# Layer norm split over ScalarE and VectorE, packed weights, and two weight loads moved, in an attention and feed-forward layer

## What was changed

Even tiles are still scaled on VectorE, odd ones on ScalarE as x * (1/std) + (-mean/std), for which VectorE works out the second coefficient. Weights of the first stage are packed on the host so that each partition's row is one piece in memory. Loads of the key and value weights are moved from the key rope of slab 3 to that of slab 5, and those of the last three pieces of the query weights from slab 5 to slab 7. SyncE fetches the first feed-forward and the output weights in head 14 rather than 15, and the output projection starts behind two more hidden tiles.

```diff
-            hold = {"kvd": 0.0, "wqr": 0.0, "rest": read.get(("kr", 3, 0))}.get(name, 0.0)
+            hold = {"kvd": 0.0, "wqr": 0.0, "rest": read.get(("kr", 5, 0))}.get(name, 0.0)
...
+        if t < len(stats) and t % 2 == 0:
+            offer("dve", known(std.get(t), end.get(("tr", t - 5)) if t >= 5 else 0.0), 0, "scale", t)
+        elif t < len(stats):
+            offer("act", known(coef.get(t), end.get(("tr", t - 5)) if t >= 5 else 0.0), 0, "scale", t)
+        t = 2 * len(coef) + 1
         if t < len(stats):
-            offer("dve", known(std.get(t), end.get(("tr", t - 5)) if t >= 5 else 0.0), 0, "scale", t)
+            offer("dve", std.get(t), 0, "coef", t)
...
-            WQ = sb(p, "wq_sb", [128, 8, 1024], BF16)
+            WQ = sb(p, "wq_sb", [128, 4, 8, 256], BF16)
...
+    def scaled(e, t):
+
+        e.wait_ge((s_lne, s_lno)[t % 2], t // 2 + 1)
...
             if t >= 5:
-                e.wait_ge(s_ln, t - 4)
+                scaled(e, t - 5)
             load_x(t)
...
-            if h == H - 1:
+            if h == H - 2:
                 e.wait_ge(s_wf, 288)
                 e.wait_ge(s_kev, len(COPIED))
                 for fc in range(6):
...
-            e.dma_start(out=dst[:, 0:n, :], in_=src.rearrange("(k p) c -> p k c", p=128)
+            e.dma_start(out=dst[:, 0:n, :].rearrange("p k c -> p (k c)"), in_=src
                         ).then_inc(landed, 16)
...
-            e.dma_start(out=WQ[:, :, 256 * i:256 * i + 256],
-                        in_=wqd[:, 256 * i:256 * i + 256].rearrange("(k p) c -> p k c", p=128)
-                        ).then_inc(s_wqt[i], 16)
+            e.dma_start(out=WQ[:, i, :, :].rearrange("p k c -> p (k c)"),
+                        in_=wqd[128 * i:128 * i + 128, :]).then_inc(s_wqt[i], 16)
...
-            if what == "read" and PSTEPS[i] == ("kr", 5, 0):
-                e.wait_ge(s_pd, read_by_dve("kr", 5, 0))
+            if what == "read" and PSTEPS[i] == ("kr", 7, 0):
+                e.wait_ge(s_pd, read_by_dve("kr", 7, 0))
                 for piece in range(1, 4):
                     load_wq(piece)
-            if what == "read" and PSTEPS[i] == ("kr", 3, 0):
+            if what == "read" and PSTEPS[i] == ("kr", 5, 0):
                 load_w(wku, wkud, 2, s_wkt)
...
-        for n in range(4, 164):
+        for n in range(4, 166):
             if n < 128:
                 hidden(n // 32, n % 32)
-            if 4 <= n < 36:
-                heads_out(n - 4)
-            elif n >= 36:
-                second((n - 36) // 32, (n - 36) % 32)
+            if 6 <= n < 38:
+                heads_out(n - 6)
+            elif n >= 38:
+                second((n - 38) // 32, (n - 38) % 32)
...
+        def scale(t):
+
+            e.wait_ge(s_cf, t // 2 + 1)
+            if t >= 5:
+                e.wait_ge(s_pmm, step("tr", t - 5))
+            e.activation(xnt[:, t % 5, :], xtile[:, t % 5, :], AF.Identity,
+                         bias=mv[:, t % 5, 4:5], scale=mv[:, t % 5, 3:4]).then_inc(s_lno, 1)
...
+        def ln_coef(t):
+
+            e.wait_ge(s_std, t + 1)
+            m = mv[:, t % 5, :]
+            after(e.reciprocal(m[:, 3:4], m[:, 2:3]))
+            e.scalar_tensor_tensor(m[:, 4:5], m[:, 0:1], -1.0, m[:, 3:4], ALU.mult, ALU.mult
+                                   ).then_inc(s_cf, 1)
...
+    def packed(a, pieces=1):
+
+        a = np.asarray(a, dtype=np.float32)
+        k, c = a.shape[0] // 128, a.shape[1] // pieces
+        return f32(a.reshape(k, 128, pieces, c).transpose(2, 1, 0, 3).reshape(pieces * 128, k * c))
```

More of the change, by code:

```diff
@@ L70, in projection_orders @@
     loaded = turn = done_slab = done_block = 0
-    x, w, stats, std, scale, at, end, read = {}, {}, {}, {}, {}, {}, {}, {}
+    x, w, stats, std, coef, scale, at, end, read = {}, {}, {}, {}, {}, {}, {}, {}, {}
     def known(*times):
@@ L145, in projection_orders @@
         elif engine == "dve":
-            took = {"stats": 1.6, "scale": 1.05}.get(what[0]) or (2.3 if what[1][0] == "kr" else 4.4)
+            took = {"stats": 1.6, "scale": 1.05, "coef": 0.4}.get(what[0]) or (2.3 if what[1][0] == "kr" else 4.4)
             free[engine] = now + took
@@ L153, in projection_orders @@
                 dve.append(what)
+            elif what[0] == "coef":
+                coef[what[1]] = now + took
+                dve.append(what)
             else:
@@ L159, in projection_orders @@
         elif engine == "act":
-            took = 0.3 if what[0] == "std" else 1.1 if what[1][0] == "tr" else 0.66
+            took = (0.3 if what[0] == "std" else 1.25 if what[0] == "scale"
+                    else 1.1 if what[1][0] == "tr" else 0.66)
             free[engine] = now + took
@@ L163, in projection_orders @@
                 std[what[1]] = now + took
+                act.append(what)
+            elif what[0] == "scale":
+                scale[what[1]] = now + took
                 act.append(what)
@@ L449, in build_program @@
     xbd, xtd = din("xb", [T, E]), din("xt", [E, 2048])
-    wqd, wqrd, wkrd = din("wq", [E, E]), din("wqr", [E, 512]), din("wkr", [E, 64])
-    wkvdd, wkud, wvud = din("wkvd", [E, 256]), din("wku", [256, E]), din("wvu", [256, E])
+    wqd, wqrd, wkrd = din("wq", [512, 2048]), din("wqr", [128, 4096]), din("wkr", [128, 512])
+    wkvdd, wkud, wvud = din("wkvd", [128, 2048]), din("wku", [128, 2048]), din("wvu", [128, 2048])
     wod, w1d, w2d = din("wo", [E, E]), din("w1", [FF, E]), din("w2", [FF, E])
@@ L471, in build_program @@
     s_tabk = [sem(f"tabk{i}") for i in range(3)]
-    s_ln, s_vh, s_pmm, s_pa, s_pd = sem("ln"), sem("vh"), sem("pmm"), sem("pa"), sem("pd")
+    s_vh, s_pmm, s_pa, s_pd = sem("vh"), sem("pmm"), sem("pa"), sem("pd")
     s_var, s_std, s_wqrt, s_wkt = sem("var"), sem("std"), sem("wqrt"), sem("wkt")
@@ L480, in build_program @@
     s_idb = sem("idb")
+    s_cf, s_lne, s_lno = sem("coef"), sem("ln_even"), sem("ln_odd")
     s_neg, s_ph = sem("neg"), sem("ph")
@@ L516, in build_program @@
             st = sb(p, "bnst", [128, 2, 2, 6], F32)
-            mv = sb(p, "bnmv", [128, 5, 4], F32)
+            mv = sb(p, "bnmv", [128, 5, 5], F32)
             SLAB = sb(p, "slab", [128, 3, 8, 256], BF16)
@@ L739, in load_wq @@
         def load_wq(i):
-            e.dma_start(out=WQ[:, :, 256 * i:256 * i + 256],
-                        in_=wqd[:, 256 * i:256 * i + 256].rearrange("(k p) c -> p k c", p=128)
-                        ).then_inc(s_wqt[i], 16)
+            e.dma_start(out=WQ[:, i, :, :].rearrange("p k c -> p (k c)"),
+                        in_=wqd[128 * i:128 * i + 128, :]).then_inc(s_wqt[i], 16)
         load_csk(3)
         load_csk(4)
-        e.wait_ge(s_ln, 19)
+        scaled(e, 18)
         load_wq(0)
@@ L874, in pe_program @@
             if kind == "tr":
-                e.wait_ge(s_ln, s + 1)
+                scaled(e, s)
                 for k in range(8):
@@ L893, in pe_program @@
                     if kind == "q":
-                        wt = WQ[:, dc, part * 128:(part + 1) * 128]
+                        wt = WQ[:, part // 2, dc, (part % 2) * 128:(part % 2) * 128 + 128]
                     else:
@@ L997, in stream @@
                 for dc in range(8):
-                    ins = e.matmul(bank, WQ[:, dc, pair * 128:(pair + 1) * 128],
+                    c = (pair % 2) * 128
+                    ins = e.matmul(bank, WQ[:, pair // 2, dc, c:c + 128],
                                    XNQ[:, dc, b * 512:(b + 1) * 512],
@@ L1116, in act_program @@
                 std(i)
+            elif what == "scale":
+                scale(i)
             else:
@@ L1247, in ln_scale @@
             e.tensor_scalar(xnt[:, t % 5, :], xtile[:, t % 5, :], mv[:, t % 5, 0:1],
-                            mv[:, t % 5, 3:4], ALU.subtract, ALU.mult).then_inc(s_ln, 1)
+                            mv[:, t % 5, 3:4], ALU.subtract, ALU.mult).then_inc(s_lne, 1)
+        def ln_coef(t):
[4 more added lines that the diff above has]
+                                   ).then_inc(s_cf, 1)
         def rope_k(n, s):
@@ L1287, in dve_program @@
                 ln_scale(i)
+            elif what == "coef":
+                ln_coef(i)
             elif PSTEPS[i][0] == "kr":
@@ L1447 @@
     base = {
-        "wq": f32(L0_attn_Wq),
-        "wqr": f32(wqr.transpose(0, 2, 1, 3).reshape(E, 512)),
-        "wkr": f32(np.concatenate([wkr, wkr[:, 16:32], wkr[:, 0:16]], axis=1)),
-        "wkvd": f32(L0_attn_Wkvd), "wku": f32(L0_attn_Wku), "wvu": f32(L0_attn_Wvu),
+        "wq": packed(L0_attn_Wq, 4),
+        "wqr": packed(wqr.transpose(0, 2, 1, 3).reshape(E, 512)),
+        "wkr": packed(np.concatenate([wkr, wkr[:, 16:32], wkr[:, 0:16]], axis=1)),
+        "wkvd": packed(L0_attn_Wkvd), "wku": packed(L0_attn_Wku),
+        "wvu": packed(L0_attn_Wvu),
         "wo": f32(L0_attn_Wo),
```

## The computation

```python
xn = _layernorm(x)                        # x: (4, 4096, 1024), no gain or bias
q_c, q_r = xn @ Wq, _rope(xn @ Wqr)       # 16 heads, 64 + 32 wide
latent = xn @ Wkvd                        # 256 wide
k_c, v = latent @ Wku, latent @ Wvu
k_r = _rope(xn @ Wkr)                     # one for all heads
attn = exp(scores - m) / (sum + C)        # causal
y = (attn @ v) @ Wo
h = pwlin_gelu(fix(xn @ w1 + b1))         # 4096 wide, rounded to 2**-8
x = x + y + fix(h @ w2 + b2)
```

## Where the time went without the edit

| what | value |
|---|---|
| time, median of 2 runs | 1515.23 us (1513.57 to 1516.88) |
| the profiled execution's own time, and its span | 1515.11 us, 1513.6 us |
| busy share of the span: TensorE, VectorE, ScalarE, GpSimd | 93%, 81%, 70%, 10% |
| first matmul behind the barrier of the first stage | at 165.93 us |
| busy from 40 to 60 us: TensorE, VectorE, ScalarE | 10.89, 16.66, 9.52 us |
| first hidden tile, in the chain of waits | at 962.64 us |

### One profiled run, no edit

How to read it: one execution, slowest core, us unless ns; L and a number is a source line. 1 busy time by engine, 2 the same in 40 slices (tenths; PEclk the granted TensorE clock), 3 DMA queues, 4 the chain that set the end, 5 groups by cost and what they waited for, 6 DMA issues and landing times.

```text
span 1513.6 us, 36330 instructions; the slowest of 8 cores (1501.9 to 1513.6 us)
## 1 busy us (share of the span) xinstructions
PE 1409.3 (93%) x11296; PEld 781.0 (52%) x11296; DVE 1229.6 (81%) x1555; ACT 1062.7 (70%) x1716; POOL 151.4 (10%) x316
## 2 busy tenths in 40 slices
PE   4489899999999999999999999889899999999997
PEld 3365354665656656566565665544344444444443
DVE  6868577899999999899998999248888988888851
ACT  3342344888888888888888888697678787878710
POOL 2030000000110001100000000002220000000011
PEclk9799999999999999999999999999999999999999
DMA  8594102215333143330201101337776656656574
GB/s 209 160 225 73 27 2 53 51 34 103 75 68 78 34 105 73 68 78 6 54 13 27 40 2 17 113 85 215 206 246 203 186 186 194 194 183 192 184 214 146
DMA packets 86022, 167.32 MB, mean 111 GB/s; under 512 B 28192, under 2 KB 34496, under 8 KB 85248
## 3 DMA queue, kind: packets, MB, share of 16 engines
q1 hardware_dynamic: 65344, 104.03, 23.1%
q0 software_dynamic: 20496, 60.96, 17.6%
HBM read 154.30 MB, written 35.65 MB: 125 GB/s over the span
## 4 chain that ended last, share of the span: by engine, by line
PE 77%; DVE 9%; DMA 7%; issue 5%; ACT 2%; POOL 1%; DVEq 0%; SPq 0%; ACTq 0%; POOLq 0%
PE ps L1012 16%; PE ps L927 16%; PE ps L1074 13%; PE ps L1030 11%; PE ps L974 8%; DMA xts<-xt 4%; PE ps L998 3%; PE ps L945 2%; PE ps L954 2%; DMA csk_sb<-csk 2%; PE ps L888 2%; DVE mx L1308 1%; PE ps L1015 1%; PE ps L932 1%; PE ps L877 1%
## 5 line engine op out<-in xcount | busy, mean ns | idle before, releaser
L1308 DVE TENSOR_REDUCE mx<-ps 128x1 f32<-128x1024 f32 (+3 forms) x640 | 641.5, 1058 | 59.8 <-PE ps L932 34.7
L1142 ACT ACTIVATE et<-ps 128x512 bf16<-128x512 f32 x1088 | 581.7, 601 | 131.4 <-PE ps L974 68.5
L1012 PE MATMUL ps<-qh,ka 115*128 115x512 bf16 (+3 forms) x1280 | 386.9, 347 | 5.0 <-ACT et L1142 2.7
L927 PE MATMUL ps<-ka,qh 112*128 112x512 bf16 (+1 forms) x1152 | 330.3, 366 | 2.4 <-DVE mx L1308 1.4
L974 PEld LDWEIGHTS ps<-va,et 128*128 128x128 bf16 x4352 | 214.8, 97 | 96.9 <-issue 22.9
L974 PE MATMUL ps<-va,et 128*128 128x65 bf16 x4352 | 246.6, 193 | 7.3 <-DVE ytok L1345 5.4
L1030 PE MATMUL ps<-xnTq,w1c 128*128 128x512 bf16 x1024 | 243.6, 381 | 4.5 <-DMA w1c<-w1bf 4.1
L1012 PEld LDWEIGHTS ps<-qh,ka 115*128 115x128 bf16 x1280 | 118.9, 97 | 97.2 <-issue 25.6
L1030 PEld LDWEIGHTS ps<-xnTq,w1c 128*128 128x128 bf16 x1024 | 100.2, 98 | 125.4 <-issue 6.4
L1178 ACT ACTIVATE t<-ps,b1t 128x512 f32<-128x512 f32 x128 | 86.7, 681 | 98.8 <-PE ps L1030 98.8
L1204 ACT ACTIVATE g<-t,biases 128x1024 f32<-128x1024 f32 x128 | 145.5, 1137 | 0.8 <-DVE hq L1379 0.6
(11 more groups left out here) (108 smaller groups left out, 1324.7 us busy)
## 6 DMA issues: line engine op xcount, KB each, us to landing
w1c<-w1bf SPq DMA_DIRECT2D x128, 256.0 KB, 3.4
w2c<-w2bf SPq DMA_DIRECT2D x128, 256.0 KB, 3.1
xtile<-xb SPq DMA_DIRECT2D x32, 512.0 KB, 5.7
w1bf<-w POOLq DMA_DIRECT2D x8, 1024.0 KB, 9.3
w2bf<-w POOLq DMA_DIRECT2D x8, 1024.0 KB, 9.7
xts<-xt POOLq DMA_DIRECT2D x32, 256.0 KB, 5.6
rsd<-os POOLq DMA_DIRECT2D x32, 256.0 KB, 4.0
rl<-rsd POOLq DMA_DIRECT2D x32, 256.0 KB, 4.3
```

The source lines that it names most:

```text
L927: ins = e.matmul(bank[:, m:m + wd], QH[0:112, hd % 3, oi * 128:(oi + 1) * 128], KA[0:112, hd % 4, at + m:at + m + wd], start=True, stop=no ...
L1012: ins = e.matmul(bank[:, at:at + w], KA[0:115, h % 4, kt * 128:(kt + 1) * 128], QH[0:115, h % 3, q0:q0 + w], start=True, stop=not own)
L1142: e.activation(weights(U)[:, 0:w], bank[:, 0:w], AF.Exp, scale=SCALE96).then_inc(s_ex, 1)
L1308: e.reduce_max(MX[:, oi, at:at + 1], slot(n)[:, 0:w], axis=AX.X).then_inc(s_mx, 1)
```

## On the chip

Run time went up by 35.2%.

The changed kernel took 2049.68 us (median of 11 runs), the kernel before 1516.08 us (median of 10): a ratio of 1.352, with a 95% interval of 1.347 to 1.356. It is 35% slower, where 1% faster was forecast.

The account below looks back on a forecast made before the run. It took the projection stage, where VectorE carries most of the chain of waits, and the attention to feed-forward seam as what matters. 5 + 4 + 4 + 2 = 15 us, from 1515 to 1500 us; predicted 1501 us, range 1489 to 1514.

Parts of the forecast that it names:

- the steady feed-forward loop is untouched: Steady attention and the steady feed-forward loop, nearly all of the time, were claimed to stay as they were.
- 2 us gained for two more hidden tiles ahead of the output projection: Seam: two more hidden tiles can cover the output projection's 2.9 us wait; 2 us counted, as they wait for ScalarE's evictions.
- 5 us for scales moved off VectorE: Projection stage: moving 16 scales to ScalarE takes 10.9 us off VectorE; about half, 5 us, counted as gain.
- 4 us for the rope table: Projection stage: VectorE idles 7.6 us for a rope table behind query weights; packed rows save about half, 4 us.
- 4 us for the weights fetched a head sooner: Seam: TensorE's 4.1 us wait for the first feed-forward weights goes when they are fetched a head sooner; 4 us.
- 13 of my 15 us: Forecast gains of 5 us (scales), 4 us (rope table) and 4 us (first feed-forward weights), out of 15 us in all.
- The slower side that I named: Projection stage: ScalarE's scales hold back transposes and x buffers beyond VectorE's saving, while later weight loads meet attention's start: 1524 us.

## Review

### Why the prediction was wrong

**The main cause.** The feed-forward loop goes in turns: eight matmuls with a tile of w1 (`hidden`), then eight with a tile of w2 (`second`). One in-order list on SyncE issues the loads of both weight streams, and each load of w2 waits for a buffer that a `second` frees. Running the output projection, and with it every `second`, two turns later delayed each of those waits by two turns, and with them the loads of w1 that stand behind. This move, the last of the parts of the change and not named in the title, took the lead (from the release of a load of w1 to its use) from two turns to none: at some 90 tiles TensorE waited about 3.9 us for weights issued just before, 348 us in all, of the 548 us by which the profiled execution grew. With only the projection put back the kernel took 1507.9 us; with only that move made in the kernel before it took 2068.5 us; and with the move kept but the loads of w1 issued two places sooner it took 1506.2 us. So the later `second` costs nothing by itself; it cost what it did because the loads of w1 stood behind loads that wait for it. The Trainium skill, in "Perfetto Trace Analysis", Optimization Strategy, says that a gap that repeats through a stretch can mean that there are too few buffers for the next tile. By that rule one would add buffers; here the gap went away with the six buffers of each stream as they were, and whether more buffers of w2 would have closed it too was not tried.

**The step that failed** is the sentence that the steady feed-forward loop is untouched, beside the term that counted 2 us gained for two more hidden tiles ahead of the output projection. The prediction followed those tiles only where they start, at the seam between attention and the feed-forward part, and not through the loop to the buffers of `second`. The numbers for it stood in the trace of the kernel before: a turn of 3.45 us and a load of 3.4 us to landing, with the 0.4 us of the issue ahead of it. Two turns of lead were ample (1507.9 us), one was marginal (with the projection one turn later instead of two, 47 us of waiting and 1562.7 us), and none cost 348 us of waiting and a lower clock besides.

**The clock added half as much again as the waits.** The feed-forward matmuls took 656.6 us of busy time instead of 480.0. With a wait of 3.3 us or more in each turn, 3.9 us on average, the granted clock was 0.69 to 0.76 in each 100 us from 1200 to 1500 us and 0.73 over the whole stretch, a mean between the levels of 1.2 and 2.4 GHz; eight matmuls that take 1.89 us in the kernel before took up to 3.57 us (granted clock 0.50 from 1411.2 to 1414.8 us, in one such). TensorE in the kernel before, then in the changed one:

```profile
1304.72 1.89 PE L1030 MATMUL ps<-xnTq,w1c 128*128 128x512 bf16 x8
```

```profile
1311.83 3.57 PE L1048 MATMUL ps<-xnTq,w1c 128*128 128x512 bf16 x8 [3.41 <-DMA w1c<-w1bf]
...
1350.24 1.89 PE L1048 MATMUL ps<-xnTq,w1c 128*128 128x512 bf16 x8 [3.49 <-DMA w1c<-w1bf]
```

The stretch from 1140 to 1990 us of the changed kernel (busy us of TensorE, weight loads, VectorE, ScalarE, GpSimd; granted clock, DMA share, GB/s):

```profile
1140.00:1990.00 850.00, 504.62 (x1421) 179.41 (x1451) 278.58 (x278) 251.95 (x274) 25.79 (x48) 0.73 0.23 71
```

With the projection one turn later, and waits of 0.5 us a turn on average, the clock was 0.98, and with no waits 1.00, so the low clock follows the waits; where the order of issue alone was mended, the clock came back with it. The Trainium skill describes such a case in "TensorE: Matmul & The Clock Gate", HAM oscillation: a loop whose compute is shorter than the wait for its load starts cold each time. The trace agrees for most turns: the compute of a turn at full clock, 3.45 us, is a little shorter than the wait of 3.9 us, and in 15 of the 26 turns from 1150 to 1400 us the eight matmuls with w1 took 3.57 us. It does not for all: in two of them, behind waits of 3.4 and 3.5 us, they took 1.89 us as in the kernel before.

**The first stage got faster by less than half of what was counted.** I counted 5 us for scales moved off VectorE and 4 us for the rope table; the stage ended 3.7 us sooner. The wait of 7.6 us for the table did go: the 1 MB of weights ahead of it, packed, landed in 15.9 us instead of 25.2, though the traffic beside it changed too. For the scales the rows show no gain: TensorE's transposes stood idle for 41 us in all, before for 49 us, but 17.8 us of it now ended with a tile scaled on ScalarE and 17.6 us with one scaled on VectorE, 35.4 us together, where 31.3 us had ended with a scaled tile before. The scales had moved, and the waits moved with them; what shrank is the idle time that ended with the rope, 17.8 to 3.3 us. Scales, packing and moved loads were not tried apart, so which of them brought the 3.7 us is not shown.

**The seam gained as counted but for the two tiles.** I counted 4 us for the weights fetched a head sooner and 2 us for the cover that two more hidden tiles give the output projection. The waits there, for the first weights of w1 and for the last heads, were 6.7 us on the mean of the eight cores before (3.7 and 3.0). In the changed kernel both are gone, but only six tiles are fetched early, and the seventh, pulled ahead of the output projection, waits 4.5 us in their place (4.1 to 5.9). With the projection put back where it was, the 2.9 us for the last heads remain and no wait for weights, so the sooner fetch is worth the 3.7 us, and the two tiles lost 1.6 us where they start.

**The rest of the change is worth about half of what was forecast for it.** Without the shift the kernel takes 1507.9 us against 1516.1 us for the kernel before, 8 us or 0.5% less, where 13 of my 15 us stood for these parts. The two times were not taken side by side, so a difference this small is not shown by them alone; the 3.7 us of the first stage and the 3.7 us of the seam account for most of it. The slower side that I named, ScalarE's scales holding back the stage to 1524 us, did not happen: the stage got shorter.

### What to carry to other kernels

Before work is moved in a software pipeline, list for each load what releases it, what stands ahead of it on its queue, and which instruction needs it; the lead is the time between that release and that use, and it has to exceed the load's time to landing with what is issued ahead of it (here 3.4 and 0.4 us). Two streams issued in one order share the tighter wait of the two, so a delay of the consumer of one takes the lead from the other. A loop that looks saturated can be one or two turns from a cliff, and a shift that promises 2 us at its start is to be priced over every turn.

### What the runs showed of the hardware that was not expected

In the changed kernel a recurring idle of 3.9 us on average, in turns of about 9.6 us, held the granted clock at 0.73 to 0.78, by core, from 1140 to 1990 us, while one of 0.5 us a turn on average, with the output projection one turn later instead of two, left it at 0.98. Apart from that, in the changed kernel cores 6 and 7 ran attention from 200 to 400 us at 0.81 while the other six had 1.00 from 200 to 600 us; which event sets that was not tried.
